# Raw weight units in two buffers, subtracted a step later, and expert weights counted and requested differently

### What does this kernel compute?

```
x = x + xattn(layernorm(x), ctx, wq, wk, wv, wo, rel_bias)   # ctx: 128 x 257 x 256, 16 heads
x = x + attn(layernorm(x), Wk, bk, Wka, bka, Wv, bv, ...)    # exp of key attention, cumulated over tokens
# ffn, on h = layernorm(x)
mult, sel = sparse_mixer_top2(h @ gate_w)                    # 8 experts
y = silu(h @ w1[e]) * (h @ w3[e])                            # 256 -> 1024
x = x + sum_e weight[e] * (y @ w2[e])                        # 1024 -> 256
```

### What was edited?

The raw unit has two buffers, and two loads are outstanding. POOL subtracts the unit of a step in the next step, behind the masked queries, and SyncE stores it in that step and requests the unit two further on. The halves `unit[0]` and `unit[1]` keep one buffer each. In the second stage the count of landed weights that a tile waits for comes from a new table, is read a tile ahead, and is waited for behind the previous tile; POOL requests expert 1 only when the first two row tiles have landed, and waits for the earlier tiles' loads before it requests more; the tables for the requests are computed behind the first tile's preparation. The constants are loaded in two transfers without a part that is no longer kept, and `ysb` is first written by ACT instead of by a memset.

```diff
-        unit_raw = sb("unit_raw", [P, 512])
+        unit_raw = sb("unit_raw", [P, 2, 512])
...
             def load_unit(w):
                 src = unit_of(w)
-                to = unit_raw[:].rearrange("p (c n) -> p c n", c=2) if w % 12 >= 8 else unit_raw[:]
-                sp.dma_start(to, src).then_inc(s_uraw, 16)
+                to = unit_raw[:, w % 2].rearrange("p (c n) -> p c n", c=2) if w % 12 >= 8 else unit_raw[:, w % 2]
+                sp.dma_start(to, src).then_inc(s_uraw[w % 2], 16)
...
             load_unit(0)
+            load_unit(1)
...
-                for w in units_at(n):
+                for w in units_at(n - 1):
                     store_unit(w)
-                    if w + 1 < UNITS:
-                        load_unit(w + 1)
+                    if w + 2 < UNITS:
+                        load_unit(w + 2)
...
                 if n + 1 < B:
                     masked_q(n + 1)
+                for w in units_at(n - 1):
+                    low_unit(w)
...
-                for w in units_at(n):
-                    low_unit(w)
...
             def high_unit(w):
-                act.wait_ge(s_uraw, 16 * (w + 1))
+                act.wait_ge(s_uraw[w % 2], 16 * (w // 2 + 1))
                 after(act, s_ust, 2 * 16 * w)
-                act.copy(unit[0][:], unit_raw[:]).then_inc(s_uhi, 1)
+                act.copy(unit[0][:], unit_raw[:, w % 2]).then_inc(s_uhi, 1)
...
             pool.wait_ge(m["s_wload"], 16 * PARTS)
+            pool.wait_ge(s_xl[0], 16)
+            pool.wait_ge(s_xl[1], 16)
             load_whole(pool, d, m, 1)
-            pool.wait_ge(s_tabled, 2)
+            pool.wait_ge(s_tabled, 3)
+            pool.wait_ge(s_plain, 1)
...
             def load_next(t):
                 pool.wait_ge(s_w2, NFH * t + 1)
+                pool.wait_ge(m["s_wload"], 2 * 16 * PARTS + 32 * t)
...
-                    need = pe.value_load(need_i[0:1, bass.ds(t, 1)], min_val=64, max_val=128 + 32 * ETILES)
-                    pe.wait_ge(m["s_wload"], need)
                     pe.wait_ge(s_xTk, t + 1)
...
                     if is_tile(t + 1):
                         load_slot(t + 1, (u + 1) % 2)
+                        need = pe.value_load(need_i[0:1, bass.ds(t + 1, 1)], min_val=64, max_val=128 + 32 * ETILES)
                     down(t, u, 0, par)
                     turn_h(t, 1)
+                    if is_tile(t + 1):
+                        pe.wait_ge(m["s_wload"], need)
+                        alone(pe, m)
...
-            done(dve.tensor_tensor(tn[:], tile, tb[:], ALU.subtract))
-            done(dve.scalar_tensor_tensor(out=tn[:], in0=te[:], scalar=2.0, in1=tn[:], op0=ALU.is_ge, op1=ALU.mult))
-            done(dve.tensor_scalar(tn[:], tn[:], 32.0, 64.0, ALU.mult, ALU.add))
-            done(dve.tensor_scalar(more[:], te[:], 1.0, 64.0, ALU.is_ge, ALU.mult))
-            dve.tensor_tensor(need_i[:], tn[:], more[:], ALU.add).then_inc(s_tabled, 1)
...
-            done(dve.memset(ysb[:], 0.0))
...
+            done(dve.scalar_tensor_tensor(out=loaded[:, 2:E], in0=ends[0:1, 0:E - 2], scalar=float(PARTS), in1=ends[0:1, 1:E - 1],
+                                          op0=ALU.add, op1=ALU.min))
+            done(dve.tensor_tensor(more[:, 0:E - 1], loaded[:, 1:E], loaded[:, 0:E - 1], ALU.subtract))
...
+            done(dve.tensor_reduce(tn[:], ct[:, :, 0:E - 1], AX.X, ALU.add))
+            dve.tensor_scalar(need_i[:], tn[:], 32.0, 64.0, ALU.mult, ALU.add).then_inc(s_tabled, 1)
...
             pick_gate(0, 0, 0)
             keep_xT(0, 0)
+            load_tables()
```

More of the change, by code:

```diff
@@ L71 @@
 C_COLS = C_MHALF + GT
+SKIPPED = (CH - 1) * GTOK
+S_IOTA8, S_TILE, S_MHALF = C_IOTA8 - SKIPPED, C_TILE - SKIPPED, C_MHALF - SKIPPED
 def after(eng, sem, value):
@@ L244, in attention_programs @@
         s_pad, s_padded = m["s_pad"], sem("padding_rows_stored")
-        s_uraw, s_uhi, s_ulo, s_ust = sem("unit_loaded"), sem("unit_high"), sem("unit_split"), m["s_ust"]
+        s_uraw, s_uhi, s_ulo, s_ust = [sem("unit_loaded0"), sem("unit_loaded1")], sem("unit_high"), sem("unit_split"), m["s_ust"]
         s_token, s_out = sem("token_steps"), m["s_xout"]
@@ L301, in sync @@
             sp.dma_start(m["x"][:, 0:GT, :], x[:, 0:GT, :]).then_inc(s_x[0], 16)
-            sp.dma_start(m["const"][:], d["const"]).then_inc(m["s_on"], 16)
+            sp.dma_start(m["const"][:, 0:C_SCAN + GTOK], d["const"][:, 0:C_SCAN + GTOK]).then_inc(m["s_on"], 16)
+            sp.dma_start(m["const"][:, S_IOTA8:C_COLS - SKIPPED], d["const"][:, C_IOTA8:C_COLS]).then_inc(m["s_on"], 16)
             sp.dma_start(wq_raw, d["wq"].rearrange("(c p) n -> p c n", p=P)).then_inc(s_small, 16)
@@ L392, in sync @@
                     store_x2(c)
-                for w in units_at(n):
+                for w in units_at(n - 1):
                     store_unit(w)
-                    if w + 1 < UNITS:
-                        load_unit(w + 1)
+                    if w + 2 < UNITS:
+                        load_unit(w + 2)
             sp.wait_ge(s_padded, 16)
         def gpsimd(pool):
-            mhalf = m["const"][:, C_MHALF:C_MHALF + GT]
+            mhalf = m["const"][:, S_MHALF:S_MHALF + GT]
             def low_ctx(n):
@@ L471, in low_unit @@
                 pool.wait_ge(s_uhi, w + 1)
-                pool.tensor_tensor(unit[1][:], unit_raw[:], unit[0][:].bitcast(F32), ALU.subtract).then_inc(s_ulo, 1)
+                pool.tensor_tensor(unit[1][:], unit_raw[:, w % 2], unit[0][:].bitcast(F32), ALU.subtract).then_inc(s_ulo, 1)
             def scatter(c, i):
@@ L481, in scatter @@
                         x3[:, c % 2, i, :], None).then_inc(s_scat, 16)
-            pool.wait_ge(m["s_on"], 16)
+            pool.wait_ge(m["s_on"], 32)
             q_root(0)
@@ L750, in tensor @@
             mm.then_inc(s_vl, 1)
-            pe.wait_ge(m["s_on"], 16)
+            pe.wait_ge(m["s_on"], 32)
             turn_q(0)
@@ L957, in vector @@
         def vector(dve):
-            scan = m["const"][:, C_SCAN:C_SCAN + CH * GTOK]
+            scan = m["const"][:, C_SCAN:C_SCAN + GTOK]
             def low_k(n):
@@ L1102, in choose @@
                 done(dve.tensor_copy(idx[:, 0:k], topi[:, 0:k, 0:TOPK]))
-                done(dve.tensor_tensor(oh[:, 0:k], m["const"][:, C_IOTA8:C_IOTA8 + E].unsqueeze(1).unsqueeze(1).broadcast_to(bc),
+                done(dve.tensor_tensor(oh[:, 0:k], m["const"][:, S_IOTA8:S_IOTA8 + E].unsqueeze(1).unsqueeze(1).broadcast_to(bc),
                                        idx[:, 0:k].unsqueeze(3).broadcast_to(bc), ALU.is_equal))
@@ L1158, in vector @@
             dve.memset(kT_parts[:, :, :, :, S:SP2].bitcast(F32), 0.0).then_inc(s_kpad, 1)
+            dve.memset(m["loaded"][:, 0:1], -2.0)
+            dve.memset(m["loaded"][:, 1:2], 0.0)
             dve.memset(m["carry"][:, GT, :], 0.0).then_inc(s_cr0, 1)
@@ L1177, in vector @@
             low_k(0)
-            dve.wait_ge(m["s_on"], 16)
+            dve.wait_ge(m["s_on"], 32)
             dve.tensor_reduce(row_sum[:], m["const"][:, C_TRI:C_TRI + P], AX.X, ALU.add).then_inc(s_token, 1)
@@ L1183, in vector @@
             dve.wait_ge(s_token, 3)
-            dve.scalar_tensor_tensor(out=token[:], in0=m["const"][:, C_TILE:C_TILE + TILES], scalar=float(P),
+            dve.scalar_tensor_tensor(out=token[:], in0=m["const"][:, S_TILE:S_TILE + TILES], scalar=float(P),
                                      in1=column[:].broadcast_to([P, TILES]), op0=ALU.mult, op1=ALU.add).then_inc(s_token, 1)
@@ L1288, in expert_programs @@
         py, pxT = bank("py"), bank("pxT")
-        s_tab, s_counts, s_tabled, s_tails = sem("table_step"), sem("counts_ready"), sem("tables_ready"), sem("tails_padded")
+        s_tab, s_counts, s_tabled, s_tails, s_plain = sem("table_step"), sem("counts_ready"), sem("tables_ready"), sem("tails_padded"), sem("base_rows_written")
         s_xl = [sem("rows_loaded0"), sem("rows_loaded1")]
@@ L1422, in tensor @@
             load_slot(0, 0)
+            pe.wait_ge(m["s_wload"], 16 * PARTS)
+            pe.wait_ge(s_tabled, 2)
             def pair(J):
@@ L1448, in scalar @@
             pad_tails(act, range(E // 2, E))
+            act.wait_ge(m["s_xout"], 16 * NG)
+            act.copy(ysb[:].rearrange("p u n -> p (u n)"), m["const"][:, 0:2 * D]).then_inc(s_plain, 1)
             def high_xT(t, u):
@@ L1488, in vector @@
             counts = m["carry"][:, GT, :]
+            loaded = m["loaded"]
             dve.tensor_copy(cnt_i[:], counts).then_inc(s_counts, 1)
@@ L1497, in vector @@
             sh, whole = [1, ETILES, E], [P, ETILES, E]
-            tile = m["const"][0:1, C_TILE:C_TILE + ETILES]
-            done(dve.tensor_tensor(cmp[:], m["const"][:, C_TILE:C_TILE + ETILES].unsqueeze(2).broadcast_to(whole),
+            tile = m["const"][0:1, S_TILE:S_TILE + ETILES]
+            done(dve.tensor_tensor(cmp[:], m["const"][:, S_TILE:S_TILE + ETILES].unsqueeze(2).broadcast_to(whole),
```

(40 more changed lines are left out.)

### What does the profiler show before the change?

How to read it: one execution, slowest core, us unless ns; L and a number is a source line. 1 busy time by engine, 2 the same in 40 slices (tenths; PEclk the granted TensorE clock), 3 DMA queues, 4 the chain that set the end, 5 groups by cost and what they waited for, 6 DMA issues and landing times.

```text
span 1903.2 us, 44405 instructions
## 1 busy us (share of the span) xinstructions
PE 1695.3 (89%) x12685; PEld 1478.2 (78%) x12686; DVE 1054.8 (55%) x3092; ACT 898.0 (47%) x2198; POOL 971.3 (51%) x1570
## 2 busy tenths in 40 slices
PE   5898999979989999899898629998989898989897
PEld 4788888879788788797787528887878787878786
DVE  4465685876857858867668653333333333333333
ACT  3676776767667667676665212222222222222222
POOL 3577677786876977868868421222222222212122
PEclk8899999999999999999898659999999999999999
DMA  4535344353353453533532551241414232332010
GB/s 151 177 123 141 123 116 137 112 158 106 121 149 102 140 134 123 152 117 118 157 107 92 193 195 37 69 138 32 171 60 146 66 135 98 105 105 98 30 39 10
DMA packets 129105, 218.19 MB, mean 115 GB/s; under 512 B 19208, under 2 KB 82238, under 8 KB 124864
## 3 DMA queue, kind: packets, MB, share of 16 engines
q1 hardware_dynamic: 113888, 140.04, 25.1%
q0 software_dynamic: 14496, 75.81, 11.3%
q10 hardware_dynamic: 576, 0.54, 0.1%
HBM read 664.50 MB, written 74.28 MB: 388 GB/s over the span
## 4 chain that ended last, share of the span: by engine, by line
PE 41%; POOL 15%; issue 14%; DMA 13%; POOLq 7%; SPq 4%; DVE 4%; ACT 1%; DVEq 0%; ACTq 0%
PE p L95 11%; DMA out_x<-ysb,owner 7%; POOLq L1340 5%; PE pk L95 5%; PE py L95 5%; DMA unit_raw<-in_w 4%; PE pv L95 4%; PE ppt L577 3%; POOL ctxT_lo L404 3%; POOL unit_lo L472 3%; PE ppt L566 2%; PE psc L552 2%; POOL qbd_f L414 2%; POOL xs_scratch L479 2%; POOL qbd_hi L414 2%
## 5 line engine op out<-in xcount | busy, mean ns | idle before, releaser
L95 PE MATMUL p<-wbuf,xT_hi 128*128 x1136 | 376.5, 413 | 49.6 <-DMA wbuf<-split_weights 37.0
L802 ACT ACTIVATE pr<-scores_biased,nmax 128x257 f32<-128x257 f32 x512 | 254.9, 501 | 79.5 <-DVE nmax L984 79.5
L95 PEld LDWEIGHTS p<-wbuf,xT_hi 128*128 128x128 f32 x1136 | 211.1, 194 | 103.8 <-issue 66.0
L1574 DVE TENSOR_TENSOR h<-g,p 128x512 f32<-128x512 f32 x142 | 97.7, 688 | 252.1 <-PE p L95 249.2
L95 PE MATMUL p<-wbuf,xT_lo 128*128 x568 | 228.1, 402 | 0.0
L404 POOL TENSOR_TENSOR ctxT_lo<-ctxT_all,ctxT_hi 128x512 fp32r<-128x512 f32 x128 | 165.4, 1292 | 117.7 <-ACT ctxT_hi L787 116.8
L95 PE MATMUL py<-wbuf,hT_hi 128*128 x1136 | 210.6, 283 | 3.8 <-DVE hT_lo L1561 3.7
L984 DVE CUSTOM_DVE_ANT_0 scores_biased<-psc,negbias_all 128x257 f32<-128x257 f32 x512 | 188.2, 423 | 32.3 <-DMA negbias_all<-rb_scratch 14.0
L95 PEld LDWEIGHTS py<-wbuf,hT_hi 128*128 128x128 f32 x1136 | 186.1, 191 | 17.1 <-issue 6.3
L577 PE MATMUL ppt<-prT,v_all 128*64 128x128 f32 x2048 | 152.4, 295 | 50.8 <-ACT prT L808 50.7
L1359 POOL DMA_INDIRECT ysb<-out_x,owner x71 | 72.8, 1026 | 213.1 <-DMA out_x<-ysb,owner 96.0
(11 more groups left out here) (242 smaller groups left out, 4326.5 us busy)
## 6 DMA issues: line engine op xcount, KB each, us to landing
wbuf<-split_weights POOLq DMA_DIRECT2D x71, 6144.0 KB
wbuf<-split_weights POOLq DMA_DIRECT2D x79, 1536.0 KB
ctxT_all<-in_ctxT SPq DMA_DIRECT2D x128, 256.0 KB, 3.5
unit_raw<-in_w SPq DMA_DIRECT2D x96, 256.0 KB, 3.1
split_weights<-unit_hi SPq DMA_DIRECT2D x96, 256.0 KB, 2.1
split_weights<-unit_lo SPq DMA_DIRECT2D x96, 256.0 KB, 2.5
xt<-xs_scratch SPq DMA_DIRECT2D x71, 132.5 KB, 2.1
stat_spread<-stat_scratch SPq DMA_DIRECT2D x56, 128.0 KB, 5.0
```

Of the source, the lines that this page charges most:

```text
L95: mm = pe.matmul(out, stationary[a], moving[b], start=(first and i == 0), stop=(last and i == len(EXACT) - 1))
L802: act.activation(pr[:, n % 2, g, :], sc[:, n % 2, g, :], ACT.Exp, bias=nmax[:, n % 2, g:g + 1], scale=-1.0, accum_out=rsum[:, n % 2, g:g + ...
L1574: dve.tensor_tensor(h[:, hf, :], g[:, hf, :], p3[hf][:], ALU.mult).then_inc(s_gated, 1)
```

### How fast was the old version?

| | |
|---|---|
| time, median of 3 | 1904.18 us |
| profiled execution, its own time | 1905.33 us |
| its span in the profile | 1903.2 us |
| busy: PE / PEld / DVE / ACT / POOL | 89% / 78% / 55% / 47% / 51% |
| mean granted clock of TensorE | 0.942 |
| 50 to 1075 us: PE busy, granted clock | 943.8 of 1025 us, 0.95 |
| 1200 to 1300 us: PE busy, granted clock | 97.37 of 100 us, 1.00 |
| 1300 to 1900 us: PE busy, granted clock | 545.35 of 600 us, 0.97 |
| ACT copy of a unit's high half, median | 618 ns |
| landing of a unit's load / of the store of its low half, median | 3.1 us / 2.5 us |
| handover: expert 1 requested / first rows requested / first expert matmul | 1116.98 / 1123.30 / 1133.56 us |

### What happened to the run time?

Change in run time: +4.8%.

The changed kernel takes 1997.31 us, the median of four runs (1993.17 to 2002.94). The kernel before took 1905.30 us in the same comparison (four runs, 1903.09 to 1907.70). The ratio is 1.0485 with a 95% interval of 1.0455 to 1.0514: slower by 92 us, where 13 us were forecast.

The account below looks back on a forecast made before the run. The prediction took the matrix engine to bound the attention and expert stages. To 1904 us it added 100 us of stall and subtracted gains of 45, 36 and 6 us, giving 1917 us, with a range from 1865 to 1965 us.

Parts of the forecast that it names:

- That ScalarE would wait for the store, in two of four steps, and hold up the copy of the probabilities: Attention stage: ScalarE may copy a unit only when the unit before is stored; 1.9 us of stall, two of four steps hit.
- 100 us lost to this stall: Attention stage: matrix engine waits behind single-buffered unit halves and their stores, 3.1 us per four steps, 32 times: 100 us lost.
- 45 us gained by two raw buffers: Attention stage: most raw loads land in time, against waits of 85.5 us (ScalarE) and 50.7 us (matrix engine); 45 us gained.
- 36 us gained in the expert stage by a count that leaves out empty requests: Expert stage: the matrix engine's 35.9 us wait on the weight count goes, as only real parts are asked for; 36 us gained.
- 6 us at the handover: Between attention and expert stage: the first rows no longer queue behind 6 MB of expert 1; 6 us gained.
- The sum: Whole kernel: 1904 + 100 - 45 - 36 - 6 = 1917 us.
- The case for faster, a store chain that hides behind the matrix engine's work and costs 30 us: Attention stage: the store chain costs 30 us instead of 100, giving 1847 us; chance of faster 0.36.
- the ring: Attention stage: context copy, masked queries, subtraction, store, next copies; context copy ends at 579.02, store lands at 586.9.
- 3.1 us for every four steps: Attention stage: stall taken for each four steps, two of them hit, 32 times; 100 us lost.

### Why the prediction had the direction and missed the size

The main cause of the measured 92 us is the wait of ScalarE's copy of a unit's high half on the store of the unit before: 222.9 us in 64 waits, where there was none. The halves have one buffer, and the change moved subtraction and store behind work that itself follows a ScalarE copy of the same step. So ScalarE's later copies come late, and the matrix engine waits for them and then runs at the lower clock. With two buffers for the halves and nothing else altered, the kernel took 1823.43 us instead of 1997.31; with subtraction and store put back in the unit's own step it took 1836.11 us. So the stall cost 174 us by the one and 161 us by the other; gains of some 68 us elsewhere leave the 92 us.

- **That ScalarE would wait for the store, in two of four steps, and hold up the copy of the probabilities.** Right, and to the count: 64 waits of ScalarE, and 62 waits of the matrix engine for that copy.
- **100 us lost to this stall.** As waiting it is well sized: between the kernel with the two things put back in the unit's step and the changed one, the matrix engine waits 106 us longer (72.1 to 177.8 us), 101 of them for the probabilities (40.0 to 140.8 us). But the loss is 161 us (1836.11 to 1997.31). The failed step is that the term counted waiting alone. In the same comparison the matrix engine is busy 50 us longer with the same matmuls (915.1 to 965.3 us), as the granted clock of the stage falls from 0.97 to 0.92. After a wait of 4.04 us for the probabilities the clock was 0.50, that is 1.2 GHz, and 16 matmuls took 1.98 us that take 1.09 us at 1.00. The Trainium skill's "TensorE: Matmul & The Clock Gate", Part 1, says that "the default state is throttled, and activity releases the throttle", with levels of 1.2 and 2.4 GHz. In this the trace agrees: 0.50 behind the wait, 1.00 in the busy stretch from 570 to 578 us. The granted clock of the stage was in the table of the kernel before, 0.95, and the prediction priced nothing with it. Without these 50 us the measured time would be some 1947 us, inside the stated range.
- **45 us gained by two raw buffers.** Mis-sized: with the units otherwise as before, the second raw buffer gives 13.5 us (1849.65 to 1836.11). The reason given for not counting all, that the stores pass the same statistics traffic, is what the run showed: ScalarE's 88.8 us of waiting for loads left 53.8 us of waiting for stores and 13.0 us for the first load, and the matrix engine's wait for the probabilities fell only from 48.0 to 40.0 us, where nearly all of 50.7 us had been counted. The discount was too small.
- **36 us gained in the expert stage by a count that leaves out empty requests.** The sign is right, and the size is 46.5 us (from the first expert matmul to the end 769.6 us before, 723.1 us after), but it is made up otherwise. The 35.9 us of waits for weights vanished, and 22.6 us of waits for VectorE's results are there (some 4 us before), so the matrix engine stands still for 32 us instead of 62, 30 us less. The other 17 us are matmuls that are busy less, 690.8 instead of 707.5 us, at a clock of 0.99 instead of 0.97: the term that was left out of the stall again, here as a gain. That the sizes lie near each other is in part luck. Which part of the stage's change (the count, its place behind the tile, the read a tile ahead) does it was not tried alone.
- **6 us at the handover.** It gave 8.4 us (22.7 to 14.3 us). Of these 6.3 us are the first rows: the first matmul on them starts 2.2 us after their request instead of 8.5 (1123.30 to 1131.76 us before, 1264.54 to 1266.73 after).
- **The sum.** 1904 + 161 - 13.5 - 46.5 - 8.4 = 1997 us, the measured time. The 161 and the 13.5 us are differences of measured times, so what this checks is only that the two gains read from the traces, 54.9 us, agree with the 54.6 us that a kernel gained with its weight units handled wholly as before and the rest changed (1904.29 to 1849.65). Against the forecast terms, the stall is 61 us worse and the buffer 31 us worse; expert stage and handover are 13 us better. The upper end of the range, 1965 us, was not worked out from a price of its own, and it left 48 us for a stall that came out 61 us worse.
- **The case for faster, a store chain that hides behind the matrix engine's work and costs 30 us.** It did not come, and the ring was even longer than priced. The prediction had 7.9 us from the context copy's end to the landed store; in the changed kernel one such stretch was 9.1 us (580.24 to 589.31). Of the 1.2 us more, 0.8 came before the subtraction and 0.4 in it (1.71 us instead of 1.29). That the waits still came to about 100 us is in part luck: 3.1 us for every four steps was a choice, and not a sum.

### What carries over to other kernels?

A second buffer in front of a stage does not decouple it while the buffer behind it is single: the wait moved from the load to the store (88.8 us became 53.8 beside the first load's 13.0), and it grew to 222.9 us when subtraction and store went a step later. With both buffers doubled the same order took 1823.43 us instead of 1997.31. Before a step of such a chain is moved one iteration later, go round the whole ring (copy, subtract, store, reuse) and compare its length with the iteration's. Where many short waits of the matrix engine are added, add to their sum the matmuls that follow them at the lower clock: here 50 us on 106.

### What did the runs show of the hardware?

- Short waits cost more than themselves. Waits of about 2.3 us each (140.8 us in 62) are in the stage whose granted clock fell from 0.96 to 0.92, and with a second pair of halves, which took away all but one of these waits, it rose to 0.98.
- GpSimd's subtraction of 128x512 took 1.71 and 2.20 us in two steps of the changed kernel, beside VectorE's scan, where its median is 1.29 us. The scan of 128x512 took 2.17 us in the first of them. Its mean was 1.35 us before, 1.67 us in the changed kernel, and 1.35 us again with the subtraction moved back to the end of the unit's own step; the matrix engine's waits for VectorE's keys went with it (8.8, 33.5 and 9.1 us). The Trainium skill's "GPSIMD Engine Reference", section 8, says that GpSimd shares its SBUF interfaces with VectorE and contends with instructions that have two SBUF inputs. The trace agrees as far as the two slow down together. It changed no verdict: moved back to the end of the step in a kernel without store waits, the subtraction made no measurable difference (ratios to before 0.9618 and 0.9578, with intervals that overlap).
